# Graph attention kernel: the edge pipeline's turn, copy, sum and add stages moved to earlier rounds

## The diff under test

Every stage from the turning of the exponentials on is moved to an earlier round. TensorE turns the exponentials of i-4 instead of i-5 at the end of round i, ScalarE copies them at i-5 instead of i-6, TensorE sums i-5 instead of i-7, and VectorE adds i-6 instead of i-8. TensorE's sums now stand after `score` and `project` in the round, and no more ahead of them. Node stages of all tiles start 8 rounds after their edges' round, not 10, and the loop has two rounds fewer.

```diff
@@ -789,7 +789,7 @@
 def node_step(t):
 
 
-    return min(step_of(t * TILE + 20), NO - 1) + 10
+    return min(step_of(t * TILE + 20), NO - 1) + 8
 
 
 def edge_pass(nc, sb, sem, ps, wts, s, layer):
@@ -1161,33 +1161,33 @@
                         m = pe.matmul(bank(t)[:, 0:D], ge[t % 2][:, c, :], w["w2"][:, c, :], start=(c == 0),
                                       stop=(c == MLP // P - 1))
                     m.then_inc(down_ready, 1)
-                old = of_step(i - 7)
+                if of_step(i - 1):
+                    score(i - 1)
+                for u in of_step(i):
+                    project(u)
+                old = of_step(i - 5)
                 if old:
-                    pe.wait_ge(wgt_ready, i - 6)
-                    if i - 7 < TAIL:
-                        hold(pe, added, i - 7)
+                    pe.wait_ge(wgt_ready, i - 4)
+                    if i - 5 < TAIL:
+                        hold(pe, added, i - 5)
                     else:
                         pe.wait_ge(lz_ready, NU)
-                        hold(pe, added, i - 8)
+                        hold(pe, added, i - 6)
                     for u in old:
                         c = u % M * (D + 1)
                         for t in range(K):
                             for h in range(H):
                                 o = t * HW + h * W
                                 q = u % M * HW + h * W
-                                m = pe.matmul(sum_bank(i - 7)[o:o + W, c:c + D + 1], wgt[:, (i - 7) % 2, t, q:q + W],
+                                m = pe.matmul(sum_bank(i - 5)[o:o + W, c:c + D + 1], wgt[:, (i - 5) % 2, t, q:q + W],
                                               rows[:, ring(u), t, u % M, h, 0:D + 1], start=True, stop=True)
                     m.then_inc(sums_ready, 1)
-                if of_step(i - 1):
-                    score(i - 1)
-                for u in of_step(i):
-                    project(u)
                 node_work(i)
-                if of_step(i - 5):
-                    pe.wait_ge(ex_ready, i - 4)
-                    hold(pe, wgt_ready, i - 5)
+                if of_step(i - 4):
+                    pe.wait_ge(ex_ready, i - 3)
+                    hold(pe, wgt_ready, i - 4)
                     for t in range(K):
-                        m = pe.transpose(ps[4][:, t * P:t * P + P], ex[:, (i - 5) % 2, t * P:t * P + P],
+                        m = pe.transpose(ps[4][:, t * P:t * P + P], ex[:, (i - 4) % 2, t * P:t * P + P],
                                          s["ident"][:, :])
                     m.then_inc(ex_turned, 1)
 
@@ -1201,10 +1201,10 @@
 
             for i in range(END):
                 new = of_step(i - 1)
-                if of_step(i - 6):
-                    act.wait_ge(ex_turned, i - 5)
-                    hold(act, sums_ready, i - 7)
-                    act.copy(wgt[:, (i - 6) % 2, :, :].rearrange("p t c -> p (t c)"), ps[4][:, 0:UE]
+                if of_step(i - 5):
+                    act.wait_ge(ex_turned, i - 4)
+                    hold(act, sums_ready, i - 6)
+                    act.copy(wgt[:, (i - 5) % 2, :, :].rearrange("p t c -> p (t c)"), ps[4][:, 0:UE]
                              ).then_inc(wgt_ready, 1)
                 for u in new:
                     relu(u)
@@ -1418,14 +1418,14 @@
             one_hot(0)
             slots = []
             for i in range(END):
-                old, here = of_step(i - 8), slots
+                old, here = of_step(i - 6), slots
                 if old:
-                    v.wait_ge(sums_ready, i - 7)
-                    hold(v, added, i - 8)
+                    v.wait_ge(sums_ready, i - 5)
+                    hold(v, added, i - 6)
                 for u, j in zip(old, here):
                     a = acc[:, bass.ds(j, 1), :].rearrange("p a c -> p (a c)")
                     c = u % M * (D + 1)
-                    m = v.scalar_tensor_tensor(a, a, s["keep"][:, u:u + 1], sum_bank(i - 8)[:, c:c + D + 1], ALU.mult,
+                    m = v.scalar_tensor_tensor(a, a, s["keep"][:, u:u + 1], sum_bank(i - 6)[:, c:c + D + 1], ALU.mult,
                                                ALU.add)
                     if u == old[-1]:
                         m.then_inc(added, 1)
@@ -1541,7 +1541,7 @@
                         v.wait_ge(mid_ready, t + 1)
                         v.tensor_tensor(split[t % 2][:, 2, :], rest[t % 2][:, :], split[t % 2][:, 1, :], ALU.subtract
                                         ).then_inc(split_ready, 1)
-                slots = slots_of(i - 7)
+                slots = slots_of(i - 5)
                 if i == node_step(LOST - 1) + 1:
                     a = acc[:, LOST_SLOT:LOST_SLOT + 2, :].rearrange("p a c -> p (a c)")
                     v.wait_ge(staged, LOST)
```

## The computation

```python
for i in range(2):
    h = layer_norm(x, ln1_g[i], ln1_b[i])
    xl = (h @ Wl[i] + bl[i]).reshape(n, 2, 128)
    xr = (h @ Wr[i] + br[i]).reshape(n, 2, 128)
    e = leaky_relu(xl[src] + xr[dst], 0.2)
    score = einsum('ehd,hd->eh', e, att[i])
    ex = exp(score - segment_max(score, dst)[dst])
    alpha = ex / (segment_sum(ex, dst)[dst] + 1e-16)
    g = segment_sum(xl[src] * alpha[..., None], dst).reshape(n, 256) + gat_b[i]
    x = x + (g @ proj_W[i] + proj_b[i])
    h = layer_norm(x, ln2_g[i], ln2_b[i])
    x = x + (gelu(h @ W1[i] + b1[i]) @ W2[i] + b2[i])
out = layernorm(x_in + x)
```

## Baseline

| what | value |
|---|---|
| time, median of 3 runs | 2214.71 us (2213.53 to 2217.89) |
| the profiled execution: its own time | 2215.72 us |
| the profiled execution: span | 2214.1 us |
| TensorE (PE) busy | 1800.7 us (81%) |
| VectorE (DVE) busy | 1318.9 us (60%) |
| ScalarE (ACT) busy | 1415.5 us (64%) |
| GpSimd (POOL) busy | 1547.2 us (70%) |
| gathers on GpSimd, L982, 1564 of them | 1496.4 us busy, 957 ns each; 483.8 us idle just before them, 468.0 us of it "issue" |
| mean granted TensorE clock | 0.949 |

### Profiler output for the unedited kernel

One profiled execution on the slowest core, in us unless ns is written; L12 is line 12 of the kernel. 1 busy time (PEld: TensorE's weight loads), 2 busy tenths in 40 slices (PEclk: granted clock), 3 DMA queues, 4 the chain that ended last, 5 costly groups with the idle time before them and its releaser, 6 DMA issues. The chain is left out here.

```text
span 2214.1 us, 66371 instructions
## 1 busy us (share of the span) xinstructions
PE 1800.7 (81%) x19001; PEld 1197.2 (54%) x19001; DVE 1318.9 (60%) x5318; ACT 1415.5 (64%) x3474; POOL 1547.2 (70%) x1664
## 2 busy tenths in 40 slices
PE   2678888888888888888847888988988889888884
PEld 1345555565565555565534555655655556555553
DVE  7544566566665666666653455665665656655654
ACT  4445667667676676676644566666666666666764
POOL 3777777777777777777407777777777777777750
PEclk9899999999999999999968999999999999999996
DMA  4655566666666566565316556556555565565530
GB/s 115 205 155 157 156 162 169 160 167 168 160 165 163 158 168 162 157 171 163 85 36 170 154 155 162 157 154 166 156 157 159 156 162 156 156 165 156 156 104 9
DMA packets 236749, 332.67 MB, mean 150 GB/s; under 512 B 51010, under 2 KB 160490, under 8 KB 236394
## 3 DMA queue, kind: packets, MB, share of 16 engines
q0 software_dynamic: 75072, 208.30, 36.4%
q1 hardware_dynamic: 161322, 120.16, 18.5%
HBM read 308.02 MB, written 20.25 MB: 148 GB/s over the span
## 5 line engine op out<-in xcount | busy, mean ns | idle before, releaser
L982 POOL DMA_INDIRECT rows<-table,src_t x1564 | 1496.4, 957 | 483.8 <-issue 468.0
L1103 PE MATMUL psum<-ident,rows 128*128 128x128 f32 x3128 | 517.6, 289 | 170.6 <-DMA rows<-table,src_t 168.7
L1103 PEld LDWEIGHTS psum<-ident,rows 128*128 128x128 f32 x3128 | 350.4, 144 | 389.7 <-DMA rows<-table,src_t 230.4
L1428 DVE SCALAR_TENSOR_TENSOR acc<-acc,keep,psum 128x129 f32 x782 | 272.7, 349 | 376.8 <-issue 230.5
L1200 ACT ACTIVATE lz<-psum 128x512 f32<-128x512 f32 x782 | 428.3, 604 | 3.1 <-PE psum L1106 2.8
L1207 ACT COPY wgt<-psum 128x256 f32<-128x256 f32 x392 | 145.4, 371 | 436.3 <-PE psum L1190 434.8
L1178 PE MATMUL psum<-rows,wgt 128*32 128x129 f32 x6256 | 261.0, 285 | 90.9 <-DVE acc L1428 49.6
L1106 PE MATMUL psum<-oh,xrw 96*128 96x256 bf16 x1564 | 308.3, 279 | 0.0
L1089 PE MATMUL psum<-lz,att_w 128*32 128x256 f32 x3128 | 257.3, 400 | 62.4 <-ACT lz L1200 59.6
L1286 ACT COPY lin<-rows 128x256 f32<-128x256 f32 x392 | 157.5, 402 | 215.8 <-issue 135.5
L1326 DVE TENSOR_SCALAR oh<-relb,win_col,less 128x256 bf16<-128x256 int16 x782 | 238.4, 350 | 20.1 <-DMA relb<-cyc_d 11.1
(11 more groups left out here) (257 smaller groups left out, 2066.6 us busy)
## 6 DMA issues: line engine op xcount, KB each, us to landing
xrw<-xr_split SPq DMA_DIRECT2D x782, 48.0 KB
relb<-rel_d SPq DMA_DIRECT2D x194, 192.0 KB
rows<-table,src_t POOLq DMA_INDIRECT x1564
relb<-cyc_d SPq DMA_DIRECT2D x194, 64.0 KB
xr_split<-split SPq DMA_DIRECT2D x50, 192.0 KB, 2.1
table<-row SPq DMA_DIRECT2D x50, 130.0 KB, 2.1
x_mid<-x SPq DMA_DIRECT2D x25, 64.0 KB
xo<-x_mid SPq DMA_DIRECT2D x25, 64.0 KB
```

The source lines that it names most:

```text
L982: pool.indirect_dma_start(rows[:, ring(u), t, u % M, :, :].rearrange("p h c -> p (h c)"), None, s["tables"][layer][0:NP, :], bass.Indirect ...
L1103: pe.matmul(z[:, o:o + P], rows[:, ring(u), t, u % M, h, 0:D], s["ident"][:, :], is_transpose=True, start=(h == 0 and t == 0), stop=False, ...
L1428: m = v.scalar_tensor_tensor(a, a, s["keep"][:, u:u + 1], sum_bank(i - 8)[:, c:c + D + 1], ALU.mult, ALU.add)
```

## Measured

New time over old: 1.0228, so slower.

The changed kernel takes 2266.49 us, the median of 8 runs (2264.62 to 2267.65), against 2214.56 us before (8 runs on the same chips). The ratio is 1.0228, 95% interval 1.0217 to 1.024: it is slower, by about 52 us. The profiled execution's own time is 2262.83 us, beside a span of 2261.2 us and a mean granted clock of 0.955 (before 0.949). That span is 47.1 us longer than the one before, so what is read from the profiles accounts for 47 of the 52 us.

What follows compares the result with a forecast made beforehand. The prediction took GpSimd's gathers, about 5.02 us a round, as the bound, with the steady part unchanged and TensorE's added waits fitting its slack. Shorter drains gave 2214.7 - 7 = 2208 us, range 2195 to 2240 us.

Steps and rivals of the forecast that it cites:

- The gathers on GpSimd set the pace: Steady part of both layers: four gathers a round, about 5.02 us, bound the round, so it can't become shorter.
- The wait for the ReLU: TensorE, steady part: its 59.6 us wait for ScalarE's ReLU should grow by about 0.5 us a round.
- the waits ahead of the sums: TensorE, steady part: waits of 49.6 and 39.7 us, 0.23 us a round, should mostly go.
- net about 0.3 us: TensorE, steady part: the longer ReLU wait less the vanished waits ahead of the sums, about 0.3 us a round.
- 0.43 us of slack: TensorE's wait for fetched rows in each of 392 rounds, claimed to absorb the net 0.3 us at no cost.
- the 168.7 us of waiting for rows: TensorE's total wait for fetched rows before the change, taken as 0.43 us in each of 392 rounds.
- The gain is in the two drains: Drains of both layers: two rounds fewer in each save 10.7 us at most, counted as 7 us.
- The 2.7 us: Second drain before the change: time per round, from five rounds of the sums' flush that took 13.4 us.
- The way to the other side: TensorE-ScalarE loop exceeds the gathers' 5.02 us in node-work rounds; 0.1 us a round costs 39 us; slower: chance 0.3.

## Looking back

### Why the prediction was wrong: the slack was counted too large and the ReLU wait too small

The prediction was 2208 us in a range of 2195 to 2240 us, and 2266.49 us were measured. **The main cause:** TensorE makes the sums behind the projections, and so no longer under its wait for the ReLUs, which ScalarE starts only after it has copied the exponentials that TensorE turned at the end of the round before. The score matmuls' wait for the ReLUs went from 59.6 to 332.9 us. Moving the sums alone, with every stage in its old round, made the kernel slower by a ratio of 1.0159 (2252.69 us) with 318.9 us of that wait; putting the ReLUs ahead of the copy in the changed kernel took it down to 30.2 us and the time to 2211.83 us, a ratio of 0.9984.

1. "The gathers on GpSimd set the pace, 5.02 us a round, and the steady part can't become shorter." Right for the kernel before, where 195 rounds took 987.6 and 981.8 us, 5.06 and 5.03 us a round. The 5.02 us are the pace of layer two, 239 gathers in 300 us; the 236 of layer one make 5.08 us. None of the three kernels in which the growth of the ReLU wait was undone (the changed kernel with the ReLUs ahead of the copy, the same with the sums ahead of the scores again, and one with every stage a single round sooner and the sums in their old place) went under it: 983.6 us was their shortest loop, although rows were freed one or two rounds sooner. Each gather's 957 ns is followed by 0.30 us of "issue", time in which GpSimd waited for nothing that the profile shows. The Trainium skill ("Perfetto Trace Analysis", "Identifying the Most-Contended Engine") takes the engine with the highest occupancy for the most contended one, and judges TensorE's headroom by its MFU (the matmul work done as a share of the peak) and by how busy its weight loads are, not its matmuls. The trace before agrees: TensorE's matmuls were busy for 81%, but its weight loads for 54% and GpSimd for 70%, and GpSimd set the pace.

2. "The wait for the ReLU should grow by about 0.5 us a round, the waits ahead of the sums, 0.23 us, should mostly go, net about 0.3 us." The direction was right and the size wrong. The ReLU wait grew by (332.9 - 59.6) / 392 = 0.70 us, the waits ahead of the sums fell from 89.3 to 3.0 us or by 0.22 us, and a wait that was not in the sum came in: 54.3 us, 0.14 us a round, for exponentials that are turned in the round that makes them. Net 0.62 us and not 0.3. This overstates the loss, since the modelled busy time of the same 19,001 matmuls fell by 66.7 us, 0.17 us a round, as the waits grew.

3. "Against 0.43 us of slack it just fits, and costs nothing." **This step failed.** The prediction spread the 168.7 us of waiting for rows over all rounds, but only a part of them lay in the steady part of the loops. TensorE's waits of the kernel before from 110 to 1080 us and from 1230 to 2140 us are these:

```profile
PE psum L1103 <- DMA rows<-table,src_t: 61.5, 46, 2.7
```

```profile
PE psum L1103 <- DMA rows<-table,src_t: 60.1, 73, 2.4
```

That is 121.6 us, 0.31 us a round; the other 47.1 us belong to the starts of the two loops, a single wait of 18.5 us among them, and pay for nothing in a round. The 0.62 us didn't go into 0.31. As an estimate, 0.62 - 0.17 - 0.31 = 0.14 us a round are lost, and the loops lost 58.7 / 390 = 0.15 us.

The path shows the same. In the changed kernel's timeline turn to scores take 1.89 us, scores to sums 2.03 us and the sums 0.58 us, 4.50 us together, and node work that stands between the sums and the turn comes on top. Eight rounds of layer one, from turn to turn between 634.74 and 676.51 us, take 4.50 us (no node work there), 6.36 (the MLP's first matmuls and the next layer's table), 5.53 and 5.58 (combining), 4.78 and 5.00 (the attention output's turn and projection), 4.44, and 5.58 us (a wait of 1.00 us for the exponentials). These are 41.77 us, 5.22 us a round. In layer two the second of them takes 5.50 us, as no table is made, and eight rounds take 40.92 us, 5.12 us a round. Both are over the 5.02 to 5.08 us of the gathers. Measured over the whole loops were 1028.8 / 195 = 5.28 us and 999.3 / 195 = 5.12 us.

4. "The gain is in the two drains, 7 us, 10.7 us at most." The direction was right, the size too small. Measured are 3.8 us between the layers and 7.5 us at the end, 11.3 us. Not all of it need come from the rounds left out: moving the sums alone, with every round kept, shortened the drains by 2.4 us. The changed kernel with the ReLUs ahead of the copy gave back 13.5 us there, with the sums ahead of the scores again 14.3 us, and the kernel with every stage a single round sooner 6.9 us. The 2.7 us are the mean of five drain rounds that took from 1.2 to 4.1 us, so that they come near the result is in part luck.

5. The way to the other side that the prediction named, the loop between TensorE and ScalarE as the new bound, is what happened. It was priced at 0.1 us a round and 39 us; the loops lost 0.15 us a round, 58.7 us. Its chance of 0.3 was small for a margin that was net 0.3 against 0.43 us at best.

Why did the change lose 41.2 us in layer one and 17.5 us in layer two, while moving the sums alone lost 21.9 and 20.1 us? A part is the clock. Two rounds of the changed kernel in layer one with the same work, and two of the kernel with only the sums moved in layer two, each from turn to turn (stretch, length, TensorE, its weight loads, VectorE, ScalarE and GpSimd busy with counts, granted clock, DMA share, GB/s):

```profile
634.74:639.24 4.50, 3.72 (x45) 2.49 (x45) 2.01 (x9) 2.56 (x7) 3.39 (x4) 1.00 0.51 126
676.51:682.57 6.06, 5.28 (x45) 3.59 (x45) 2.01 (x9) 2.56 (x7) 3.79 (x4) 0.72 0.48 131
```

```profile
1395.66:1400.90 5.24, 3.81 (x48) 2.38 (x44) 2.54 (x10) 3.62 (x9) 4.02 (x5) 1.00 0.46 133
1436.31:1443.16 6.85, 5.42 (x48) 3.34 (x44) 2.36 (x10) 3.62 (x9) 5.21 (x6) 0.75 0.58 149
```

Once the loop through TensorE is the bound, such a drop lengthens the round by 1.6 us. Behind the starts of the loops, the profiled execution of the changed kernel has eight of these rounds in layer one and none in layer two, 12.7 us together; with only the sums moved there are none in layer one and six in layer two, 9.5 us. Without them, by this count, the change lost 28.5 and 17.5 us, and moving the sums alone 21.9 and 10.6 us, so that layer one lost 11 us more than layer two in both. Only layer one makes the next layer's table, which lengthens one round in eight by 0.86 us. Between the two kernels 7 us a layer are left: in each eight rounds the changed kernel took 41.77 us, with a wait for exponentials, and the other 41.43 us, with a shorter wait of TensorE for a copy of ScalarE (`lin`). What stays open is what the drops of the clock cost the kernel before, whose granted clock was 0.98 in the steady part of both loops, and why the clock fell in just these rounds.

### What to carry to other kernels

When work is moved within an engine's round, look for the wait that it was filling. If two engines pass each other work in both directions, add up that loop once around with nothing hidden in it, and compare with the pace of the bound engine, node work included. Before sums of waits are used as slack, cut them to the steady stretch, since what stands at a start or an end can't be spent in a round. And where an instruction waits in front of another that could already run, change their places first: here this single swap on ScalarE was worth some 55 us, more than the whole shortening of the pipeline.

### What the runs showed of the hardware

- Gathers on GpSimd follow each other every 1.25 us, 0.95 us of busy time and 0.30 us of "issue", in the timelines before and after, also where TensorE is the slower one. The Trainium skill ("Perfetto Trace Analysis", "Summary: the profiler window per engine type") says that for such a DMA the recorded slice is the generation of descriptors and not the movement of data. The trace before agrees: the second gather of layer two ends at 1161.69 us, and TensorE stands for the rows until 1163.97 us.

```profile
1160.74 0.95 POOL L982 DMA_INDIRECT rows<-table,src_t  x1 [0.30 <-issue]
...
1163.97 1.11 PE L1103 MATMUL psum<-ident,rows 128*128 128x128 f32 x4 [18.45 <-DMA rows<-table,src_t]
```

- The granted clock falls inside a loop, too, for a few us: from 678.6 to 681.7 us of the changed kernel it was 0.53, near the lower of its two levels (1.2 of 2.4 GHz), and 1.00 from 674.0 to 678.3 us, where TensorE was busy for 2.61 of 4.30 us. Four turnings of rows took 1.12 us there and 0.66 us at 637.19 us, in the round with the same work.
